# Layer 3's query weights folded into its keys, other counts of constant products in three layers' attention, and layer 2's shared experts at other steps

**Profiler page.** How to read it: one execution, slowest core, us unless ns; L and a number is a source line. 1 busy time by engine, 2 the same in 40 slices (tenths; PEclk the granted TensorE clock), 3 DMA queues, 4 the chain that set the end, 5 groups by cost and what they waited for, 6 DMA issues and landing times.

```text
span 694.0 us, 13651 instructions
## 1 busy us (share of the span) xinstructions
PE 590.9 (85%) x3946; PEld 455.4 (66%) x3946; DVE 406.1 (59%) x1637; ACT 293.6 (42%) x732; POOL 293.4 (42%) x354
## 2 busy tenths in 40 slices
PE   5788879799947889989995889888899998898991
PEld 3366755599923667659993456654799855655991
DVE  3665764588856767342224886745588676653443
ACT  3446524144415554324441555442344345433660
POOL 3111477366631015477552201467266611272551
PEclk9979999999979988599998999999999999779996
DMA  8990011323255000022224100012233140012214
GB/s 260 230 418 31 17 39 43 82 78 89 76 158 216 1 0 32 17 72 71 75 58 130 42 1 2 24 43 84 58 89 90 44 122 1 0 50 79 61 50 129
DMA packets 56200, 54.88 MB, mean 79 GB/s; under 512 B 8216, under 2 KB 50992, under 8 KB 55072
## 3 DMA queue, kind: packets, MB, share of 16 engines
q1 hardware_dynamic: 48288, 39.75, 19.8%
q0 software_dynamic: 7840, 14.25, 6.3%
HBM read 34.99 MB, written 20.86 MB: 80 GB/s over the span
## 4 chain that ended last, share of the span: by engine, by line
PE 55%; DVE 10%; issue 10%; POOL 8%; ACT 6%; DMA 5%; DVEq 4%; SPq 1%; POOLq 0%; ACTq 0%
PE bank L894 16%; PE bank L906 11%; POOL slots L570 6%; PE bank L727 5%; PE bank L711 4%; ACT pay L989 2%; DVE x L1569 2%; PE bank L613 2%; PE bank L882 2%; PE bank L849 2%; PE bank L672 2%; PE bank L851 2%; PE bank L685 2%; PE bank L866 2%; DVE stat L1159 2%
## 5 line engine op out<-in xcount | busy, mean ns | idle before, releaser
L600 POOL DMA_INDIRECT result<-xn,row x133 | 131.3, 987 | 111.2 <-DVE row L1519 98.7
L570 POOL DMA_INDIRECT slots<-pay,pos x112 | 110.9, 990 | 60.9 <-issue 32.8
L533 POOL TENSOR_TENSOR rstd<-spread,minus_half 128x4 f32<-128x4 f32 (+1 forms) x33 | 34.2, 1036 | 211.0 <-DVE spread L1152 178.6
L894 PE MATMUL bank<-xnT,gat 128*128 128x128 f32 x808 | 109.9, 280 | 1.1 <-DVE gat L1528 1.1
L906 PE MATMUL bank<-w,hsh 128*128 (+1 forms) x752 | 106.3, 276 | 2.9 <-DVE hsh L1535 1.1
L894 PEld LDWEIGHTS bank<-xnT,gat 128*128 128x128 f32 x808 | 99.4, 194 | 2.4 <-ACT xnT L1082 1.3
L906 PEld LDWEIGHTS bank<-w,hsh 128*128 128x128 f32 x752 | 94.8, 192 | 4.0 <-issue 3.0
L613 PE MATMUL bank<-onesb 128*128 128x512 bf16 x224 | 68.3, 444 | 16.2 <-DMA pay<-result 16.2
L727 PEld LDWEIGHTS bank<-vblk,probT 128*128 128x128 f32 x384 | 51.2, 201 | 38.0 <-issue 25.1
L727 PE MATMUL bank<-vblk,probT 128*128 128x36 f32 x384 | 51.6, 282 | 13.7 <-ACT probT L1029 10.6
L1546 DVE COPY xn<-bank 128x128 f32<-128x128 f32 x110 | 31.4, 286 | 50.0 <-PE bank L906 40.3
(11 more groups left out here) (233 smaller groups left out, 1033.0 us busy)
## 6 DMA issues: line engine op xcount, KB each, us to landing
xg<-slots SPq DMA_DIRECT2D x133, 64.5 KB
w<-in_w SPq DMA_DIRECT2D x4, 2048.0 KB, 11.9
pay<-result SPq DMA_DIRECT2D x21, 256.0 KB, 4.4
w<-in_w SPq DMA_DIRECT2D x1, 2560.0 KB, 19.3
w<-in_w SPq DMA_DIRECT2D x1, 2304.0 KB, 14.3
result<-xn,row POOLq DMA_INDIRECT x133
slots<-zeros SPq DMA_DIRECT2D x2, 1032.0 KB, 24.3
slots<-pay,pos POOLq DMA_INDIRECT x112, 2.4
```

The lines of the kernel that those rows point to most:

```text
L570: pool.indirect_dma_start(out=(slots1[k] if l == 1 else slots)[:, :], out_offset=bass.IndirectOffsetOnAxis(ap=pos[:, t, k:k + 1], axis=0), ...
L600: pool.indirect_dma_start(out=result[:, :], out_offset=bass.IndirectOffsetOnAxis(ap=row[:, s % TURN:s % TURN + 1], axis=0), in_=ysb[:, s % ...
L894: last = pe.matmul(bank[2 + p][:, c * P:(c + 1) * P], weights[:, c * P:(c + 1) * P], xgT[:, p, :], start=True, stop=True)
```

**Old kernel.**

| | us |
|---|---|
| median of 3 runs | 698.18 |
| the runs | 695.52, 698.18, 699.17 |
| the profiled execution | 695.84 |
| its span | 694.0 |
| busy: PE, PEld, DVE, ACT, POOL | 590.9, 455.4, 406.1, 293.6, 293.4 |
| constant products (line 613), 224 | 68.3 busy, 444 ns each |
| mean granted PE clock | 0.927 |

**Computes.**

```python
x = x + tanh(g_xattn[l]) * attention_l(layernorm(x), ctx)     # l = 0..3
x = x + tanh(g_ffn[l])   * experts_l(layernorm(x))
# layers 0 to 2: 16 heads of width 8, an output product Wo (with a bias in 0 and 2);
#   layer 1 normalises ctx, layer 2 has a key mask
# layer 3: one head of width 128, keys and values are the same rows, no output product
q = query @ Wq + bq;  v = ctx @ Wv + bv
context = softmax(q @ v.T) @ v
# experts, 8 in each layer, inner width 256 (layers 0, 2) or 512 (1, 3):
#   0: top 2, swiglu, plus 1 shared expert    1: top 2, at most 256 tokens each, gelu
#   2: top 2, swiglu, plus 2 shared experts   3: top 1, gelu
```

**Patch.** Four things are done.

1. Layer 3 folds its query weights into the keys. Its scores become bq3 · kT3 (one product of 128 columns for a group, its stationary side the bias column broadcast) plus the tokens' transpose times kT3q = Wq · kT3, with Wq now laid down transposed. The queries product, its copy and their constant products go; ACT's copy of the transposed tokens writes the queries' buffer, and for groups 2 and 3 it waits for the scores two groups back.
2. Layer 3's keys, values and the folded keys are made behind layer 1's walk and `next_context` (`last_context`, `fold_keys`) and no longer at step 20 of layer 2.
3. The counts of constant products change, in the value products of layers 0, 1 and 2 above all.
4. The ten parts of layer 2's shared experts have a step each, 17 to 28; nine are in the walk (steps 17, 18, 19, 20, 24, 24, 25, 26, 27) and one behind it, and the exponential of layer 2's picked logits moves on ACT from step 23 to behind the last part, followed by a dummy Silu.

In the diff, the first `last_context` is PE's, the second ACT's and the third DVE's.

```diff
-        BUSY_VALUES = [{15: 6}, {14: 2, 15: 3}, {13: 2, 14: 2, 15: 2}]
-        BUSY_TOKENS = [{}, {}, {}, {0: 1, 1: 1, 2: 1, 3: 1}]
-        BUSY_QUERIES = [{}, {}, {}, {0: 2, 1: 2, 2: 2, 3: 2}]
+        BUSY_VALUES = [{2: 1, 3: 3, 4: 2, 7: 6, 8: 1, 15: 8}, {**{n: 1 for n in range(2, 13)}, 13: 2, 14: 3, 15: 4},
+                       {**{n: 1 for n in range(2, 7)}, 13: 2, 14: 2, 15: 2}]
+        BUSY_TOKENS = [{}, {0: 3}, {}, {0: 3, 1: 3, 2: 3, 3: 3}]
+        BUSY_QUERIES = [{}, {0: 8}, {}, {}]
+        BUSY_SCORES3 = {0: 5, 1: 2, 2: 2, 3: 2}
-        BUSY_ROUTED = [{}, {2: 3, 3: 3}, {2: 2, 3: 3}, {0: 2, 1: 2, 2: 2, 3: 3}]
-        BUSY_LOGITS = [{2: 14}, {2: 5, 3: 6}, {2: 2, 3: 6}, {0: 1, 1: 2, 2: 5, 3: 6}]
-        BUSY_RANKS = [{}, {2: 5, 3: 10}, {2: 3}, {2: 4, 3: 12}]
-        BUSY_BEFORE_LOOP = [8, 22, 0, 24]
-        BUSY_AT_FIRST = 0
+        BUSY_ROUTED = [{}, {2: 3, 3: 3}, {2: 2}, {0: 2, 1: 2, 2: 2, 3: 3}]
+        BUSY_LOGITS = [{2: 14}, {2: 6, 3: 6}, {}, {0: 1, 1: 2, 2: 5, 3: 6}]
+        BUSY_RANKS = [{}, {2: 5, 3: 12}, {}, {0: 2, 1: 2, 2: 4, 3: 20}]
+        BUSY_BEFORE_LOOP = [16, 14, 14, 24]
+        BUSY_AT_FIRST = 8
-        FIRST_PART = [20, 0, 24, 0]
+        PART_AT = [list(range(20, 32)), [], [17, 18, 19, 20, 24, 24, 25, 26, 27, 28], []]
...
+            def fold_keys():
+                pe.wait_ge(Z["c_kT"], 4)
+                pe.matmul(bank[4][:, P:2 * P], attnw[:, 9, :], kT3[:], start=True, stop=True).then_inc(Z["c_fold"], 1)
+            def last_context():
+                pe.wait_ge(Z["c_kT"], 3)
+                pe.matmul(bank[4][:, 0:P], WK[3], ctxT[:], start=True, stop=True).then_inc(Z["c_k"], 1)
+                for b in range(B):
+                    pe.matmul(bank[5][0:KEYS, b * P:(b + 1) * P], ctxT[:, b * KEYS:(b + 1) * KEYS], WV[3],
+                              start=True, stop=False)
+                    last = pe.matmul(bank[5][0:KEYS, b * P:(b + 1) * P], ones[:, 0:KEYS],
+                                     rows[0:1, R["bv3"]:R["bv3"] + P], start=False, stop=True)
                 last.then_inc(Z["c_v"], 1)
...
             def scores3(l, g):
-                pe.wait_ge(Z["a_qT"], g_at(l, g) + 1)
                 pe.wait_ge(Z["a_sub"], n_at(3, g))
                 if g == 0:
                     pe.wait_ge(Z["s_x"], 2 * NG)
+                    pe.wait_ge(Z["c_folded"], 1)
+                pe.matmul(bank[2][:, 0:GT * KEYS].rearrange("p (t k) -> p t k", t=GT), C["bq3"].to_broadcast([P, P]),
+                          kT3[:, g * KEYS:(g + 1) * KEYS].unsqueeze(1).to_broadcast([P, GT, KEYS]), start=True, stop=False)
+                pe.wait_ge(Z["a_xT"], g_at(l, g) + 1)
                 for t in range(GT):
                     last = pe.matmul(bank[2][:, t * KEYS:(t + 1) * KEYS], qT[:, g % 2, t * P:(t + 1) * P],
-                                     kT[:, g * KEYS:(g + 1) * KEYS], start=True, stop=True)
+                                     kT3q[:, g * KEYS:(g + 1) * KEYS], start=False, stop=t == GT - 1)
                 last.then_inc(Z["a_s"], 1)
+                keep_busy(7, BUSY_SCORES3[g])
...
-                        pe.wait_ge(Z["c_blk"], l + 2)
+                        pe.wait_ge(Z["c_blk"], l + 3)
...
                 if l == 1:
                     next_context(l, 0)
+                    last_context()
+                    fold_keys()
...
+            def last_context():
+                act.wait_ge(Z["c_k"], 4)
+                act.activation(kT3[:], bank[4][:, 0:P], ACT.Identity, bias=C["bv3"]).then_inc(Z["c_kT"], 1)
+                act.wait_ge(Z["c_fold"], 1)
+                act.copy(kT3q[:], bank[4][:, P:2 * P]).then_inc(Z["c_folded"], 1)
...
             def copy_tokens(l, g):
                 act.wait_ge(Z["a_xt"], g_at(l, g) + 1)
+                if l == 3:
+                    if g >= 2:
+                        act.wait_ge(Z["a_s"], n_at(3, 0) + g - 1)
+                    act.copy(qT[:, g % 2], bank[0][:]).then_inc(Z["a_xT"], 1)
+                    return
...
                 rest_of_parts(l, shared)
+                if l == 2:
+                    exp_logits(l)
+                    preload(ACT.Silu)
...
+            def last_context():
+                dve.wait_ge(Z["c_v"], 4)
+                dve.tensor_copy(v3[:].rearrange("p b d -> p (b d)"), bank[5][0:KEYS, :]).then_inc(Z["c_blk"], 1)
```

More of the change, by code:

```diff
@@ L286, in flamingo @@
               dict(combine=-9, stats=-7, scale=-6, tokens=-5, queries=-4, stats_r=7, scale_r=8, tokens_r=9,
-                   logits=10, pick=11, ranks=12, scatter=12, place=13, next_context=20),
+                   logits=10, pick=11, ranks=12, scatter=12, place=13),
               dict(combine=-11.5, stats=-11.5, scale=-6, tokens=-5, queries=-5, stats_r=4, scale_r=5, tokens_r=7,
@@ L351, in walk @@
                             part(l - 1, g, i)
-                at = s - behind - FIRST_PART[l]
-                if part is not None and 0 <= at < len(shared_parts(l)):
-                    part(l, *shared_parts(l)[at])
+                for at, (g, i) in zip(PART_AT[l], shared_parts(l)):
+                    if part is not None and at + behind == s:
+                        part(l, g, i)
         def rest_of_parts(l, part, between=(), behind=0):
-            rest = shared_parts(l)[max(0, last_step(l) + 1 - behind - FIRST_PART[l]):]
+            rest = [p for at, p in zip(PART_AT[l], shared_parts(l)) if at + behind > last_step(l)]
             for n in range(max(len(rest), len(between))):
@@ L628, in context @@
                 pe.matmul(out[:, 0:P], WK[l], src[:], start=True, stop=True).then_inc(Z["c_k"], 1)
[L629 to L641, removed]
+                for b in range(B):
+                    keys = ctxR[:, 1 if l == 1 else 0, b].rearrange("p j k -> p (j k)")
+                    last = pe.matmul(bank[6][:, b * P:(b + 1) * P], keys, WV[l], start=True, stop=l != 0)
+                    if l == 0:
+                        last = pe.matmul(bank[6][:, b * P:(b + 1) * P], ones[:],
+                                         rows[0:1, R["bv0"]:R["bv0"] + P], start=False, stop=True)
+                last.then_inc(Z["c_v"], 1)
+            def fold_keys():
[4 more added lines that the diff above has]
+                pe.matmul(bank[4][:, 0:P], WK[3], ctxT[:], start=True, stop=True).then_inc(Z["c_k"], 1)
+                for b in range(B):
+                    pe.matmul(bank[5][0:KEYS, b * P:(b + 1) * P], ctxT[:, b * KEYS:(b + 1) * KEYS], WV[3],
+                              start=True, stop=False)
+                    last = pe.matmul(bank[5][0:KEYS, b * P:(b + 1) * P], ones[:, 0:KEYS],
+                                     rows[0:1, R["bv3"]:R["bv3"] + P], start=False, stop=True)
                 last.then_inc(Z["c_v"], 1)
@@ new lines, in context @@
+                dve.wait_ge(Z["c_kT"], l + 1)
+                if l == 0:
+                    dve.tensor_copy(router0_b[:], bank[5][:, 3 * P:3 * P + E])
+                for b in range(B):
+                    dve.tensor_tensor(kblk[:, b],
+                                      kT[:, b * KEYS:(b + 1) * KEYS].unsqueeze(1).to_broadcast([P, HEADS, KEYS]),
+                                      headmask[:].unsqueeze(2).to_broadcast([P, HEADS, KEYS]), ALU.mult)
+                dve.wait_ge(Z["c_v"], l + 1)
@@ new lines, in context @@
+                for b in range(B):
+                    last = dve.tensor_tensor(
+                        vblk[:, b, :, 0:HC * HD].rearrange("p c (j d) -> p c j d", j=HC),
+                        bank[6][:, b * P:(b + 1) * P].rearrange("p (c j d) -> p c j d", c=NC, j=HC),
+                        chunkmask[:].unsqueeze(1).unsqueeze(3).to_broadcast([P, NC, HC, HD]), ALU.mult)
+                last.then_inc(Z["c_blk"], 1)
+            def last_context():
+                dve.wait_ge(Z["c_v"], 4)
+                dve.tensor_copy(v3[:].rearrange("p b d -> p (b d)"), bank[5][0:KEYS, :]).then_inc(Z["c_blk"], 1)
```

47 lines of the change are left out of this document (13 added, 34 removed).

**Forecast.** No engine is full and PE's clock falls in places: three quarters of 12.2 us clock terms (9.15) plus 1.25 gives 10.4 off 695.84, 685.4; 1.2 added for the median gives 686.6. Range 678 to 695.

**Outcome.** The kernel now needs 0.88% less time.

| | before | changed |
|---|---|---|
| median, us | 697.58 (9 runs, 695.50 to 701.09) | 691.81 (9 runs, 688.31 to 694.04) |
| ratio of the runs | | 0.9912, 95% interval 0.9883 to 0.9941 |
| profiled execution | 695.84 | 688.56 |

The account below looks back on a forecast made before the run.

Parts of the forecast that it names:

- Layer 0: Attention: DVE's three waits for value products fall at full clock, net +3.3 us; faster first products before the loop, +1.5.
- Layer 1's start: Constant products before layer 1's first scores: a third of DVE's 3.23 us wait at the lower clock goes, +1.0.
- Layer 1's middle and tail: Layer 1 from 250 us on: faster clock gives net +1.2 us to 262.5, and 5.2 in the tail.
- two waits put at 5.2 together: Layer 1's tail: DVE's 2.48 us wait and group 3's transposes 2.80 late, both ending on PE alone; together 5.2.
- three quarters for all clock terms: All layers: the clock's falls change from run to run, so 9.15 us of the 12.2 is counted.
- The price of the fifteen products: Layer 1, tiles 2 to 15: five of fifteen added constant products on the path, costing 1.0 us.
- Layer 2: Attention: four of five added products on the path, -0.9 us; tail: routing 2.0 late but loop readier, +0.4.
- Layer 3: Queries product and its constant products gone: group 0's transposes start 1.96 us earlier at best, taken as +1.75.
- A: Rival: clock won only where PE idled before its fall; layer 1 from 250 stays slow; about 694 us median; chance 0.20.
- B: Rival, slower: added products become attention's bound, about 19 with no wait to hide in; about 704.6 us median; chance 0.09.
- C: Rival: constant products change nothing either way; only the fold and shared experts move the time; about 697 us; chance 0.11.
- Its own signs: Layer 1's tail near clock 1.00, layer 0's 2 us waits gone; wrong if both fail or layer 2's routing exceeds 3 late.

Follow-up runs that it names:

- before_again: The kernel before, unchanged, profiled a second time; one execution, no ratio; layer 1's attention and tail 83.6 us, layer 2 from tile 12 to loop 58.6 us.
- counts01: The kernel before with only the new counts of constant products in layers 0 and 1; ratio 0.9919 (0.9878 to 0.9960).
- after_again: The changed kernel, unchanged, profiled a second time; one execution, no ratio; layer 1's attention 60.74 us, its attention and tail 85.9 us.

**Why the prediction was right, and its size twice too large.**

Means of the stages, new code less old, from the profiles: layer 0 168.5 (11) against 172.4 (3), -3.9; the gap before layer 1 20.4 against 21.0, -0.6; layer 1's attention and tail 85.7 (9) against 88.2 (4), -2.4; layer 2's attention 53.1 (10) against 52.7 (4), +0.3; its tail +0.6; layer 3 -0.1. Together -6.1, which is the measured difference. The match is in part luck: by the spread of these means the sum is uncertain by some 3 us (an estimate, one standard error), and without before_again layer 1's term would be -4.0.

That the counts raise the clock does not hang on single profiles. Over whole runs of one series the granted clock was 0.904 to 0.924 in 25 of the kernel before (mean 0.913) and 0.924 to 0.939 in ten of counts01 (0.933); the changed kernel's nine have 0.937 to 0.951. Among the runs of the kernel before, in the three series, the time falls by 5.0 to 6.5 us for each 0.01 of clock (straight lines through them), so 0.020 would be worth 10 to 13, an estimate; counts01's ratio gives 5.7. The rest went into the products' own price, or the clock was won where no wait ends on PE; no run separates the two.

- **Layer 0** (3.3 + 1.5 forecast): 3.9, about right, but as a mean: 3.0 in the attention, 21.33 to 92.46 in the kernel before, and 0.5 in the loop, where two of three profiles of the old code had no slow start. Of the three waits of DVE two fell to 0.9 in the changed kernel (the first kept 1.65) and one in after_again (2.10 and 2.53 stood). The same code at nearly the same instants kept 1.00 from 31 to 45 in the changed kernel and 0.83 in after_again:

```profile
31.00:45.00 14.00, 12.00 (x60) 8.03 (x61) 9.91 (x30) 6.35 (x14) 2.12 (x2) 0.83 0.91 350
```

- **Layer 1's start** (1.0): 0.6. The old code made 20.4 of it too, once.
- **Layer 1's middle and tail** (1.2 + 5.2 = 6.4): 2.4. This is the term that failed. Of the two waits put at 5.2 together one (2.48) ends the attention, the other (2.80) lies in the tail, so some 3.6 were forecast for the attention and 2.8 for the tail. In the attention the mechanism held: with one product in a tile it had 1.00 nine times of nine, and it gave 2.0 (60.73 against 62.71). In the tail it held in four of nine, and the tail gave 0.5 (24.99 against 25.45). The step read the waits off one profile, as if the fall at 275 to 292 belonged to the code. It was the longest of four draws (91.6; 89.7, 87.8, 83.6). Taking three quarters for all clock terms was the right thought and far too little. The price of the fifteen products, 1.0 forecast, is about 60.73 - 59.42 = 1.3, or somewhat more, since the 59.42 holds a fall (0.98). The prediction's reading that DVE waits 0.58 or nothing at full clock was wrong too: it waits over 2 us at some tiles of layer 1 whatever the clock. The first row is of the kernel before, the second of the changed kernel, both at 1.00:

```profile
225.12 0.26 DVE L1277 RECIPROCAL rinv<-bank 128x16 f32<-128x16 f32 x1 [2.48 <-PE bank L727]
219.24 0.26 DVE L1306 RECIPROCAL rinv<-bank 128x16 f32<-128x16 f32 x1 [2.48 <-PE bank L740]
```

- **Layer 2** (-0.9 and +0.4): -0.3 and -0.6, the net right, the way not. The x update is late (mean 20.1 against 16.2 after tile 12), by 3.9 and not 2.9, the last scatter ends 3.4 later and the load comes 4.3 later. The loop's tables, which the prediction never named, end about when the last scatter lands: they hold the load in two of the new code's five profiles and in two of the old code's six. What it gave back is also larger: the old parts delay the first product up to 8.8 behind the load, the new ones 3.2 to 4.1. And the earlier trace rows were the best of six draws of the old code (clock 1.00 over the tail, 0.80 to 0.94 in all other profiles).
- **Layer 3** (+1.75): 0.1. The 1.96 came where it was put (1.94). The step that cost the removed products at nothing, their successors coming "while PE waits for ACT's copy or after the scores", failed: PE's idle 2.31 brought the lower clock onto the next products, 1.43 at the maximum. Its rows are a gap's two ends, and the prediction did not ask who runs next at what clock.
- **Rivals.** A named about 694, and 691.8 lies nearer to it (2.2) than to the forecast of 686.6 (5.2); but its mechanism is refuted in layer 1's attention, and stands in part for the tail. The Trainium skill, "TensorE: Matmul & The Clock Gate", section "Why this matters for your kernels", advises against idle gaps of PE between bursts of products. Layer 3's gap agrees, though it is shorter than those that the page warns of: 2.31 idle with a slow product behind it, 0.35 with none. B and C are out by the ratio, and C also by the clock of the whole runs.
- **Its own signs.** Of what the prediction said would show it, layer 1's tail came at 1.00 in the changed kernel and layer 0's waits went in part. One sign of being wrong came: layer 2's routing was to be late by no more than 3 us, and the last scatter ended 3.6 later by the pair, 3.4 by the means; the first product was to stand within 3 us of the load and stood 3.78 behind it. The time lies in the range all the same: the early parts gave most of that delay back, and layer 1's shortfall is of a size that the range allowed.

**What to carry to other kernels.**

Where the clock falls in one execution and not in the next, one profile of before is a draw: take a second one before pricing a fall, and price the stage's mean, not its worst. A removed product is not free on an engine whose clock depends on work: look at who runs after the gap. And when a stage has two late chains (here the last scatter's landing and the tables), moving work off one shows only as far as the other.

**What was not expected of the hardware.**

Identical instructions at nearly identical times got 1.00 in one execution and 0.83 in another (31 to 45 us, above). Twice the constant products in layer 1's tiles did not hold, in one profile, what single ones held in nine (0.97 against 1.00). Layer 1's attention without them, at 0.98, was 1.3 us shorter than with them at 1.00.
